# A gated two-layer residual block on one core: order of the first loads, banks for the transposed x1, order of the rounding steps and of the last turn

## Chip, cores and metric

The kernel runs on one core of a Trainium2 chip. The metric is the device time of one execution in microseconds, lower is better. Three executions of the kernel before took 127.76, 127.91 and 128.01 us, a median of 127.91. All times of the trace are us from the start of its span.

## What is computed

x is [32, 32, 256] in float32 (32 samples of 32 channels), `itok` holds one index of 0 to 7 per sample. Cut to what matters:

```python
def reference(x, itok, w0, Wg, Wu, Wd, Ag, Bg, Au, Bu, Ad, Bd):
    x = x + jnp.einsum('bct,bcd->bdt', x, w0[itok])           # first layer
    def lora(x, W, A, B):                                     # per sample: its own A and B
        return jnp.einsum('bsd,df->bsf', x, W) + jnp.einsum(
            'bsr,brf->bsf', jnp.einsum('bsd,bdr->bsr', x, A[itok]), B[itok])
    h = jax.nn.silu(lora(x, Wg, Ag, Bg)) * lora(x, Wu, Au, Bu)  # 256 -> 1024
    return x + lora(h, Wd, Ad, Bd)                              # 1024 -> 256, rank 16
```

## The kernel before

The 1024 tokens (sample, channel) are cut into eight groups of 128 tokens, four samples each; four groups make a half of 512 tokens, and the kernel goes through the halves one after the other (`u` = 0, 1). All products of the second layer are made three times: each operand is split into a rounded part (`_hi`, made by ScalarE with a copy to fp32r) and a rest (`_lo`, made by VectorE as the difference), and TensorE adds hi x hi, lo x hi and hi x lo in PSUM. Each engine has a program of its own, written out in order by hand, and the engines meet at semaphores. There is no planner.

*First layer.* A group's x (128 x 256) is multiplied with a block diagonal matrix made of its samples' w0 plus the identity. `diagonal` copies four 32 x 32 blocks to their places, even groups on VectorE, odd ones on GpSimd; the block's number is read from the indices into a register (`adapters`). `l0(g)` (L472) makes the product, which leaves x1 transposed in PSUM (`x1T_ps`), two banks (`gate_ps[0]`, `gate_ps[1]`) in turn. ScalarE copies it to SBUF as `xT` (`x1_out`, L338), then rounds `xT` to `xs_hi` (`x1_hi`, L342), and VectorE makes `xs_lo` (`x1_lo`, L665). `l0` of groups 2 and 3 waits until the bank's last content is copied. Groups 4 to 7 follow in the second layer of the first half (`L0_AFTER`).

*Ranks in.* For two groups at a time (`h` = 0 to 3, 256 tokens) `rank_in` (L485) multiplies x1 with the A of all eight adapters (12 matmuls of 256 columns), VectorE keeps the rows of the own adapter with a mask (`ranks_place`, L681; the mask `table_own` is made once by `table_mask`), ScalarE rounds (`ranks_hi`, L352) and VectorE makes the rest (`ranks_lo`, L691). A itself is split once (`a_round`, `a_rest`).

*Tiles.* For each of eight tiles `t` of 128 of the 1024 columns, `main` makes the product with Wg or Wu (6 matmuls of 512 columns, two banks each), and `ranks` adds B times the ranks (3 matmuls). Tile `j` counts over both halves, 18 matmuls each. In the first half ScalarE and VectorE split W's and B's columns two tiles ahead (`weight_hi`, `weight_lo`, `b_round`, `b_rest`). `silu` (ScalarE), `hidden` (VectorE, times up), `hidden_hi` and `hidden_lo` make the hidden layer. Wd comes into the place of W's first half behind tile 3 and is split in `wd_round` and `wd_rest` at the tiles 6 and 7, together with Ad and Bd of groups 0 and 1 (`ad_round`, `ad_rest`, `bd_round`, `bd_rest`).

*Second layer.* `down(g)` adds, for one group, the residual (two transposes of `xT`) and eight tiles of three matmuls of 320 columns: Wd's 256 and the group's own Ad's 64, side by side in `wdx`. VectorE spreads the ranks (`rank_place`), TensorE turns them (`rank_turn`, L585) during the next group, ScalarE and VectorE split them (`rank_hi`, `rank_lo`), `rank_out` (L592) multiplies with Bd, ScalarE copies the result out (`final`) and SP stores it. The own Ad of a group is gathered by GpSimd (`gather_ad`), the own Bd by SP's DMAs (`gather_bd`), each two or four groups ahead. `RANKS_AFTER` puts `rank_in(2)` behind group 1 and `rank_in(3)` behind group 3. For the last group the last three tiles are made with Ad's columns first and Wd's after them, into another bank (`last_y`), so that the last ranks are turned meanwhile.

*Queues.* SP issues, in this order: the indices, x of groups 0 and 1, x of 2 and 3, half of Wg's and of Wu's first columns, B, the other W, B, Ad, x of 4 to 7, the gathers of Bd, Wd. ScalarE issues w0, A, the other halves of Wg and Wu and the indices for all partitions before its table load.

Of the kernel before, what the change touches and what calls it, by code (L numbers as in the profile page):

```python
# [5 lines left out]
F32 = mybir.dt.float32  # L6
# [7 lines left out]
def cond_resid_kernel(nc, x, idx, w0, Wg, Wu, Wd, A_in, B_all, A_down, out):  # L14
# [27 lines left out]


# [3 lines left out]
    with ExitStack() as ctx:  # L47
# [66 lines left out]
        x_in = [sem(f"x_in{i}") for i in range(3)]  # L114
# [76 lines left out]

        def x1T_ps(g):
            return gate_ps[g % 2][:, 0:D].rearrange("p (k t) -> p k t", k=K)
# [14 lines left out]
        X_LOADS = [slice(0, 2), slice(2, GU), slice(GU, G)]  # L208
        X_AT = [slice(0, 2), slice(2, GU), slice(0, GU)]
# [21 lines left out]
        def _(sp):  # L231
            sp.dma_start(idx_i[:], idx.partition_broadcast(1)).then_inc(idx_in, 16)
            load_x(sp, 0)
            load_x(sp, 1)
# [13 lines left out]
            load_x(sp, 2)  # L248
# [79 lines left out]
        def _(act):  # L328
            act.dma_start(w0_rep[:], w0).then_inc(w0_in, 16)
            act.dma_start(a_raw[:], A_in).then_inc(a_in, 16)  # L330
            load_w(act, Wg, 0, 1)
            load_w(act, Wu, 0, 1)
            act.dma_start(idx_all[:], idx.partition_broadcast(P)).then_inc(idx_all_in, 16)
# [8 lines left out]
            def x1_hi(g):  # L342
                act.wait_ge(xT_ready, g + 1)
                act.activation(xs_hi[:, :, group(g)], xT[:, g], ACT.Copy).then_inc(x1_hi_ready, 1)

            def a_round():
                act.wait_ge(a_in, 16)
                for m in range(2):
                    act.activation(a_hi[:, m], a_raw[:, m].rearrange("p n k r -> p k n r"), ACT.Copy
                                   ).then_inc(a_hi_ready, 1)  # L350
# [70 lines left out]
            b_round(0)  # L421
            ranks_hi(1)
            weight_hi(0, 1)
            weight_hi(1, 1)
            b_round(1)
            for j in range(KK):
# [5 lines left out]
                if j >= KK - 2:  # L432
                    wd_round(j - (KK - 2))
                    ad_round(j - (KK - 2))
                    bd_round(j - (KK - 2))
                hidden_hi(j)
            for u in range(U):
                if u:
                    ranks_hi(RANKS_AFTER[GU - 1])
                    for j in range(KK, J):  # L440
                        if j == KK:
                            rank_hi(GU - 1)
                            final(GU - 1)
# [412 lines left out]
```

## Time and profile before

| | |
|---|---|
| median of 3 runs | 127.91 us |
| the profiled execution | 128.09 us, its span 126.3 us |
| busy share: TensorE, VectorE, ScalarE, GpSimd | 92%, 50%, 45%, 12% |
| granted TensorE clock | 1.00 in every slice |
| busy share of the DMA engines in 3 to 18 us | 0.96 to 1.08 |

| load | queue, issued at | KB | us to landing |
|---|---|---|---|
| w0 | ScalarE, 0.75 | 128 | 2.1 |
| A | ScalarE, 1.15 | 256 | 4.1 |
| x, groups 0 and 1 | SP, 1.17 | 256 | 4.3 |
| x, groups 2 and 3 | SP, 1.6 | 256 | 6.1 |
| Wg, other half | ScalarE, 1.65 | 256 | 5.8 |
| Wg | SP, 2.14 | 256 | 7.0 |
| Wu, other half | ScalarE, 2.15 | 256 | 6.8 |
| Wu | SP, 2.65 | 256 | 8.2 |
| indices for all partitions | ScalarE, 2.67 | 16 | 8.5 |
| B, eight loads | SP, 3.13 to 6.8 | 64 each | 5.9 the last |

A row of the timeline gives the start, the length, the engine, the line and what is written from what, with the count where several are merged; the bracket names how long the engine stood idle before it and what ended that. Matmuls overlap: the length of one holds its way through the array, and the distance of two starts is what it costs. A landing time counts from the issue. The chain that ended last is TensorE for 78% of the span.

### The profile page before, as it was taken

Reading aid. Unit: us, or ns where it says so; the run is one execution under the profiler, and the core shown is the slowest. Engines: PE = TensorE matmul, PEld = TensorE weight load, DVE = VectorE, ACT = ScalarE, POOL = GpSimd, SP = SyncE. Lnnn points to the kernel's source line nnn. Section 1 sums busy time; section 2 is a strip of 40 time slices with the busy share of each in tenths; the row PEclk is TensorE's granted clock in tenths of the full one; section 3 lists DMA queues with packets and bytes.
Section 4 is the critical chain, followed back from the end, with each engine's and each line's share of the span. In section 5 each row is a group of like instructions: output and inputs, shape, how many; then the busy total and the mean of one; then the engine's idle time right before and its main releaser. Section 6 shows DMA issues by size and latency. Waiting matters only on the chain.

```text
span 126.3 us, 2011 instructions
## 1 busy us (share of the span) xinstructions
PE 115.9 (92%) x639; PEld 102.0 (81%) x639; DVE 63.6 (50%) x141; ACT 56.9 (45%) x114; POOL 15.2 (12%) x56
## 2 busy tenths in 40 slices
PE   6776989999999998999979999999999999979871
PEld 6775958888888887999969888888888889978860
DVE  4642998868976698434173645432244232141411
ACT  0475687855686568243455353232223311044120
POOL 3532006300000013403030304000000000000000
PEclk9999999999999999999999999999999999999999
DMA  3999995118000000001020210000000000010111
GB/s 60 305 327 269 298 309 151 42 41 314 22 0 0 3 0 26 21 0 61 22 77 11 73 52 0 0 5 0 0 0 0 0 0 0 0 47 0 42 42 44
DMA packets 6556, 8.40 MB, mean 67 GB/s; under 512 B 1298, under 2 KB 4498, under 8 KB 6546
## 3 DMA queue, kind: packets, MB, share of 16 engines
q1 hardware_dynamic: 5826, 7.34, 19.9%
q10 hardware_dynamic: 720, 0.93, 2.4%
q8 instruction: 5, 0.08, 0.3%
q14 instruction: 5, 0.04, 0.1%
HBM read 7.23 MB, written 1.05 MB: 66 GB/s over the span
## 4 chain that ended last, share of the span: by engine, by line
PE 78%; DVE 7%; ACT 7%; DMA 3%; issue 3%; SPq 0%; ACTq 0%
PE y_ps L571 7%; PE y_ps L573 6%; PE y_ps L572 6%; PE gate_ps L523 5%; PE gate_ps L525 5%; PE up_ps L525 5%; PE gate_ps L529 5%; PE up_ps L523 5%; PE up_ps L529 5%; DMA x_sb<-in_x 3%; PE gate_ps L541 3%; PE gate_ps L543 3%; PE gate_ps L542 3%; PE up_ps L543 3%; PE up_ps L542 3%; PE up_ps L541 3%
## 5 line engine op out<-in xcount | busy, mean ns | idle before, releaser
L571 PE MATMUL y_ps<-wdx,hT_hi 128*128 128x320 f32 (+1 forms) x64 | 20.9, 326 | 1.8 <-DVE wdx L714 1.4
L728 DVE TENSOR_TENSOR sg<-up_ps,sg 128x512 f32<-128x512 f32 x16 | 11.1, 692 | 21.9 <-PE up_ps L543 20.0
L389 ACT ACTIVATE sg<-gate_ps 128x512 f32<-128x512 f32 x16 | 9.6, 598 | 23.2 <-PE gate_ps L543 23.1
L573 PE MATMUL y_ps<-wdx,hT_lo 128*128 128x320 f32 (+1 forms) x64 | 19.7, 307 | 0.0
L572 PE MATMUL y_ps<-wdx,hT_hi 128*128 128x320 f32 (+1 forms) x64 | 19.6, 307 | 0.0
L319 POOL COPY ad_grp<-ad_raw 128x128 f32 x32 | 10.3, 363 | 55.4 <-DVE wdx L714 48.1
L571 PEld LDWEIGHTS y_ps<-wdx,hT_hi 128*128 128x128 f32 x64 | 12.1, 189 | 2.7 <-ACT wdx L373 1.8
L732 DVE TENSOR_TENSOR hT_lo<-sg,hT_hi 128x512 fp32r<-128x512 f32 x16 | 11.1, 693 | 4.9 <-ACT hT_hi L395 4.9
L395 ACT ACTIVATE hT_hi<-sg 128x512 fp32r<-128x512 f32 x16 | 10.0, 626 | 6.1 <-DVE sg L728 6.1
L572 PEld LDWEIGHTS y_ps<-wdx,hT_hi 128*128 128x128 f32 x64 | 12.1, 189 | 0.0
L573 PEld LDWEIGHTS y_ps<-wdx,hT_lo 128*128 128x128 f32 x64 | 12.0, 188 | 0.0
L714 DVE TENSOR_TENSOR wdx<-ad_grp,wdx 128x512 fp32r<-128x512 f32 x8 | 5.5, 688 | 9.3 <-ACT wdx L373 9.3
L523 PE MATMUL up_ps<-xs_hi,w_hi 128*128 128x512 f32 x32 | 9.9, 392 | 0.0
L523 PE MATMUL gate_ps<-xs_hi,w_hi 128*128 128x512 f32 x32 | 9.9, 390 | 0.0
L525 PE MATMUL gate_ps<-xs_lo,w_hi 128*128 128x512 f32 x32 | 9.9, 390 | 0.0
L529 PE MATMUL gate_ps<-xs_hi,w_lo 128*128 128x512 f32 x32 | 9.9, 389 | 0.0
L525 PE MATMUL up_ps<-xs_lo,w_hi 128*128 128x512 f32 x32 | 9.9, 390 | 0.0
L529 PE MATMUL up_ps<-xs_hi,w_lo 128*128 128x512 f32 x32 | 9.8, 389 | 0.0
L358 ACT ACTIVATE w_hi<-w_raw 128x256 fp32r<-128x256 f32 x16 | 9.7, 650 | 0.0
L698 DVE TENSOR_TENSOR w_lo<-w_raw,w_hi 128x256 fp32r<-128x256 f32 x16 | 9.2, 611 | 0.0
L401 ACT ACTIVATE xd_hi<-side_ps 128x128 fp32r<-128x128 f32 x8 | 2.2, 278 | 12.2 <-PE side_ps L590 12.1
L751 DVE TENSOR_TENSOR xd_lo<-side_ps,xd_hi 128x128 fp32r<-128x128 f32 x8 | 2.3, 290 | 9.9 <-ACT xd_hi L401 9.9
(87 smaller groups left out, 210.3 us busy)
## 6 DMA issues: line engine op xcount, KB each, us to landing
b_raw<-in_B_all SPq DMA_DIRECT2D x16, 64.0 KB, 5.9
bd_raw<-in_B_all SPq DMA_DIRECT2D x32, 32.0 KB, 2.1
w_raw<-in_Wd SPq DMA_DIRECT2D x2, 512.0 KB, 3.9
out_dram<-out_sb SPq DMA_DIRECT2D x8, 128.0 KB, 1.7
w_raw<-in_Wg SPq DMA_DIRECT2D x3, 256.0 KB, 6.2
w_raw<-in_Wu SPq DMA_DIRECT2D x3, 256.0 KB, 7.5
x_sb<-in_x SPq DMA_DIRECT2D x2, 256.0 KB, 5.2
ad_raw<-in_A_down SPq DMA_DIRECT2D x1, 512.0 KB, 6.4
```

The source lines that it names most:

```text
L319: last = pool.tensor_copy(ad_grp[:, g % 2, :, s, :], ad_raw[:, bass.ds(ns[s], 1)].rearrange("p a t r -> p (a t) r"))
L358: act.activation(w_hi[:, m, t], w_whole(m, t), ACT.Copy).then_inc(w_hi_ready, 1)
L389: act.activation(sg[:, j % 2], gate_ps[j % 2][:], ACT.Silu).then_inc(silu_ready, 1)
L395: act.activation(hT_hi[:, j % KK], sg[:, j % 2], ACT.Copy).then_inc(hT_hi_ready, 1)
L523: pe.matmul(ps, w_hi[:, m, t, k], xs_hi[:, k], start=(k == 0), stop=False)
L525: pe.matmul(ps, w_hi[:, m, t, k], xs_lo[:, k], start=False, stop=False)
L529: pe.matmul(ps, w_lo[:, m, t, k], xs_hi[:, k], start=False, stop=False)
L571: pe.matmul(ps, hT_hi[:, t, group(g)], hi, start=(start and t == ts[0]), stop=False, skip_group_check=True)
L572: pe.matmul(ps, hT_hi[:, t, group(g)], lo, start=False, stop=False, skip_group_check=True)
L573: mm = pe.matmul(ps, hT_lo[:, t, group(g)], hi, start=False, stop=(stop and t == ts[-1]), skip_group_check=True)
L728: dve.tensor_tensor(sg[:, j % 2], up_ps[j % 2][:], sg[:, j % 2], ALU.mult).then_inc(h_ready, 1)
L732: dve.tensor_tensor(hT_lo[:, j % KK], sg[:, j % 2], hT_hi[:, j % KK].bitcast(F32), ALU.subtract).then_inc(hT_lo_ready, 1)
```

## The change

The loads of x are split in four: group 0, group 1, groups 2 and 3, groups 4 to 7. SP sends group 0 behind the indices; ScalarE sends group 1 second, then the indices for all partitions, then A and W. The first four groups' x1 get a bank each (`y_ps[0]`, `y_ps[1]`, `gate_ps[1]`, `side_ps`), so `l0(0)` to `l0(3)` stand in a row without a wait for the bank; the warming matmuls write `gate_ps[0]`, and the three between the first groups go. `x1_hi` reads PSUM, `x1_lo` too, and the copy `x1_out` comes later, in the order 2, 3, 0, 1. A's two roundings stand between those of x1. `rank_in(0)` and `rank_in(1)` stand in a row. `ranks_of_first` replaces `ranks` in tiles 0 and 8: both products' terms with the rounded ranks first, those with the rest last. The gate's ranks go ahead of the up product in all other tiles. Wd is split at tiles 4 and 5, Ad and Bd of the first groups at 6 and 7. In the second layer (`second_layer`) the next group's Ad and the ranks in are split ahead of the turned ranks, Bd behind the final copy. The last turn stands ahead of the last two tiles.

```diff
+    WD_AT = [4, 5]
+    AD_AT = [6, 7]
...
+        x1T_banks = [y_ps[0], y_ps[1], gate_ps[1], side_ps] + [gate_ps[g % 2] for g in range(GU, G)]
+        OUT_ORDER = [2, 3, 0, 1, 4, 5, 6, 7]
+        def x1T_taken(g):
+            return OUT_ORDER.index(g) + 1
...
-        X_LOADS = [slice(0, 2), slice(2, GU), slice(GU, G)]
-        X_AT = [slice(0, 2), slice(2, GU), slice(0, GU)]
+        X_LOADS = [slice(0, 1), slice(1, 2), slice(2, GU), slice(GU, G)]
+        X_AT = [slice(0, 1), slice(1, 2), slice(2, GU), slice(0, GU)]
...
             sp.dma_start(idx_i[:], idx.partition_broadcast(1)).then_inc(idx_in, 16)
             load_x(sp, 0)
-            load_x(sp, 1)
+            load_x(sp, 2)
...
             act.dma_start(w0_rep[:], w0).then_inc(w0_in, 16)
+            load_x(act, 1)
+            act.dma_start(idx_all[:], idx.partition_broadcast(P)).then_inc(idx_all_in, 16)
             act.dma_start(a_raw[:], A_in).then_inc(a_in, 16)
             load_w(act, Wg, 0, 1)
             load_w(act, Wu, 0, 1)
-            act.dma_start(idx_all[:], idx.partition_broadcast(P)).then_inc(idx_all_in, 16)
...
+            def x1_hi(g):
+                act.wait_ge(x1T_done, g + 1)
+                act.activation(xs_hi[:, :, group(g)], x1T_ps(g), ACT.Copy).then_inc(x1_hi_ready, 1)
             def x1_out(g):
-                act.wait_ge(x1T_done, g + 1)
+                act.wait_ge(x1_lo_ready, g + 1)
                 act.activation(xT[:, g], x1T_ps(g), ACT.Copy).then_inc(xT_ready, 1)
...
-            x1_out(0)
             x1_hi(0)
-            x1_out(1)
+            a_round(0)
             x1_hi(1)
-            a_round()
-            x1_out(2)
+            a_round(1)
             x1_hi(2)
-            x1_out(3)
             x1_hi(3)
             weight_hi(0, 0)
+            weight_hi(1, 0)
             ranks_hi(0)
-            weight_hi(1, 0)
+            weight_hi(0, 1)
             b_round(0)
             ranks_hi(1)
-            weight_hi(0, 1)
+            x1_out(2)
             weight_hi(1, 1)
             b_round(1)
             for j in range(KK):
...
+                if j == 0:
+                    x1_out(3)
+                    x1_out(0)
+                if j == 1:
+                    x1_out(1)
+                if j in WD_AT:
+                    wd_round(WD_AT.index(j))
+                if j in AD_AT:
+                    ad_round(AD_AT.index(j))
+                    bd_round(AD_AT.index(j))
                 hidden_hi(j)
...
+            def second_layer(g):
+                for n in L0_AFTER.get(g - 1, ()):
+                    x1_hi(n)
+                if g + 1 < G:
+                    ad_round(g + 1)
+                for n in L0_AFTER.get(g - 1, ()):
+                    x1_out(n)
+                if g - 1 in RANKS_AFTER:
+                    ranks_hi(RANKS_AFTER[g - 1])
+                rank_hi(g - 1)
+                final(g - 1)
+                if g + 1 < G:
+                    bd_round(g + 1)
...
+            def ranks_of_first(j):
+                u = j // KK
+                both = [gate_ps[j % 2][:], up_ps[j % 2][:]]
+                pe.wait_ge(xt_hi_ready, 2 * (u + 1))
+                if u == 0:
+                    pe.wait_ge(b_hi_ready, 1)
+                for m in range(2):
+                    pe.matmul(both[m], b_hi[:, m, 0], xt_hi[:, m], start=False, stop=False)
+                if u == 0:
+                    pe.wait_ge(b_lo_ready, 1)
+                for m in range(2):
+                    pe.matmul(both[m], b_lo[:, m, 0], xt_hi[:, m], start=False, stop=False)
+                pe.wait_ge(xt_lo_ready, 2 * (u + 1))
+                for m in range(2):
+                    pe.matmul(both[m], b_hi[:, m, 0], xt_lo[:, m], start=False, stop=True
+                              ).then_inc((gate_done, up_done)[m], 1)
             def tile(j):
                 main(j, 0)
+                ranks(j, 0)
                 main(j, 1)
-                ranks(j, 0)
                 ranks(j, 1)
...
             warm(WARM)
-            l0(0)
-            warm(WARM_MORE)
-            l0(1)
+            for g in range(GU):
+                l0(g)
             warm(WARM_MORE)
             rank_in(0)
-            l0(2)
-            l0(3)
             rank_in(1)
...
-            down_tiles(g, last_y, WD, last_tiles, True, False)
+            down_tiles(g, last_y, WD, last_tiles[:1], True, False)
             rank_turn(g)
+            down_tiles(g, last_y, WD, last_tiles[1:], False, False)
             rank_out(g)
...
+            dve.wait_ge(idx_in, 16)
+            own_0 = adapters(ENG.DVE, 0)
             dve.wait_ge(dve_step, 4)
             dve.wait_ge(w0_in, 16)
...
-            dve.wait_ge(idx_in, 16)
-            diagonal(dve, 0, adapters(ENG.DVE, 0))
+            diagonal(dve, 0, own_0)
             diagonal(dve, 2, adapters(ENG.DVE, 2))
             x1_lo(0)
+            a_rest(0)
             x1_lo(1)
-            a_rest()
-            table_mask()
+            a_rest(1)
             x1_lo(2)
             x1_lo(3)
+            table_mask()
             ranks_place(0)
...
+            def second_layer(g):
+                rank_place(g - 1)
+                for n in L0_AFTER.get(g - 1, ()):
+                    x1_lo(n)
+                if g + 1 < G:
+                    ad_rest(g + 1)
+                if g - 1 in RANKS_AFTER:
+                    ranks_place(RANKS_AFTER[g - 1])
+                    ranks_lo(RANKS_AFTER[g - 1])
+                rank_lo(g - 1)
+                if g + 1 < G:
+                    bd_rest(g + 1)
```

## Rows read from the trace of the kernel before

**Rows 1.** The page's part 1: busy us, share of the span, instructions.
```profile
PE 115.9 (92%) x639; PEld 102.0 (81%) x639; DVE 63.6 (50%) x141; ACT 56.9 (45%) x114; POOL 15.2 (12%) x56
```

**Rows 2.** Timeline of the front, TensorE and ScalarE: start, length, what, idle before it.
```profile
1.07 3.80 PE L470 MATMUL side_ps<-pe_warm 128*128 128x128 f32 x18 [1.07 <-DVE pe_warm L652]
...
5.61 0.71 PE L482 MATMUL gate_ps<-w_diag,x_sb 128*128 128x128 f32 x4 [0.74 <-DMA x_sb<-in_x]
...
6.35 0.38 ACT L340 ACTIVATE xT<-gate_ps 128x256 f32<-128x256 f32 x1 [1.70 <-PE gate_ps L482]
...
8.23 0.71 ACT L349 ACTIVATE a_hi<-a_raw 128x256 fp32r<-128x256 f32 x2
...
16.12 0.63 ACT L354 ACTIVATE xt_hi<-xt 128x512 fp32r<-128x512 f32 x1 [0.79 <-DVE xt L686]
...
17.58 0.47 PE L541 MATMUL gate_ps<-xt_hi,b_hi 128*128 128x512 f32 x1 [0.57 <-DVE xt_lo L693]
...
19.04 0.62 PE L523 MATMUL gate_ps<-xs_hi,w_hi 128*128 128x512 f32 x2
```

**Rows 3.** DMA issues of the front, KB and us to landing; SP's gathers in the timeline.
```profile
x_sb<-in_x SPq DMA_DIRECT2D x1, 256.0 KB, 4.3
...
x_sb<-in_x SPq DMA_DIRECT2D x1, 256.0 KB, 6.1
...
a_raw<-in_A_in ACTq DMA_DIRECT2D x1, 256.0 KB, 4.1
...
w_raw<-in_Wu ACTq DMA_DIRECT2D x1, 256.0 KB, 6.8
...
w_raw<-in_Wu SPq DMA_DIRECT2D x1, 256.0 KB, 8.2
...
b_raw<-in_B_all SPq DMA_DIRECT2D x1, 64.0 KB, 5.9
...
14.69 12.77 SPq L259 DMA_DIRECT2D bd_raw<-in_B_all  x16
```

**Rows 4.** Windows: busy us of each engine, clock, DMA share, GB/s, in the tiles.
```profile
30.00:40.00 10.00, 10.00 (x46) 8.29 (x45) 7.04 (x15) 6.57 (x12) 0.00 (x0) 1.00 0.17 69
```

**Rows 5.** Timeline, end of the first tiles and groups 0 to 3.
```profile
47.62 0.38 PE L558 MATMUL y_ps<-ident,xT 128*128 128x128 f32 x2
...
48.72 1.23 DVE L709 TENSOR_TENSOR wdx<-w_raw,wdx 128x1024 fp32r<-128x1024 f32 x1
...
49.46 0.31 PE L573 MATMUL y_ps<-wdx,hT_lo 128*128 128x320 f32 x1
...
50.09 0.38 PE L571 MATMUL y_ps<-wdx,hT_hi 128*128 128x320 f32 x1 [0.32 <-DVE wdx L709]
...
52.20 1.09 PE L482 MATMUL gate_ps<-w_diag,x_sb 128*128 128x128 f32 x8
...
56.10 0.28 PE L597 MATMUL y_ps<-bd_grp,xd_hi 128*128 128x256 f32 x1
...
65.06 0.31 PE L573 MATMUL y_ps<-wdx,hT_lo 128*128 128x320 f32 x1
...
66.32 0.33 PE L590 MATMUL side_ps<-ident,xd 128*128 128x128 f32 x1 [0.94 <-DVE xd L744]
```

**Rows 6.** Timeline, the starts of group 5 and of group 6.
```profile
107.05 0.31 PE L573 MATMUL y_ps<-wdx,hT_lo 128*128 128x320 f32 x1
...
107.33 0.39 PE L571 MATMUL y_ps<-wdx,hT_hi 128*128 128x320 f32 x1
...
111.13 0.31 PE L573 MATMUL y_ps<-wdx,hT_lo 128*128 128x320 f32 x1
...
112.37 0.38 PE L571 MATMUL y_ps<-wdx,hT_hi 128*128 128x320 f32 x1 [0.71 <-DVE wdx L714]
```

**Rows 7.** Timeline, the tail.
```profile
121.50 0.38 ACT L463 ACTIVATE last_part<-y_ps 128x256 f32<-128x256 f32 x1
...
123.15 0.35 PE L597 MATMUL gate_ps<-bd_grp,xd_hi 128*128 128x256 f32 x1 [0.78 <-DVE xd_lo L751]
```

More of the change, by code:

```diff
@@ L113, in cond_resid_kernel @@
         w0_in = sem("w0_in")
-        x_in = [sem(f"x_in{i}") for i in range(3)]
+        x_in = [sem(f"x_in{i}") for i in range(4)]
         a_in = sem("a_in")
@@ L247, in _ @@
             sp.wait_ge(x1T_done, GU)
-            load_x(sp, 2)
+            load_x(sp, 3)
             sp.wait_ge(idx_in, 16)
@@ L431, in _ @@
                     b_round(j + 2)
[L432 to L435, printed above, removed]
-                hidden_hi(j)
[L437 to L443, printed above, removed]
-                        silu(j)
-                        if j == KK:
-                            ad_round(GU + 1)
-                            bd_round(GU + 1)
-                        hidden_hi(j)
-                for g in range(u * GU + 1, (u + 1) * GU):
-                    if g - 1 in L0_AFTER:
-                        for n in L0_AFTER[g - 1]:
-                            x1_out(n)
-                            x1_hi(n)
-                    rank_hi(g - 1)
-                    final(g - 1)
-                    if g + 1 < G:
-                        ad_round(g + 1)
-                        bd_round(g + 1)
-                    if g - 1 in RANKS_AFTER:
-                        ranks_hi(RANKS_AFTER[g - 1])
@@ L461, in _ @@
+            for g in range(1, GU):
+                second_layer(g)
+            ranks_hi(RANKS_AFTER[GU - 1])
+            rank_hi(GU - 1)
+            final(GU - 1)
+            for j in range(KK, J):
+                silu(j)
+                if j == KK:
+                    ad_round(GU + 1)
+                    bd_round(GU + 1)
+                hidden_hi(j)
+            for g in range(GU + 1, G):
+                second_layer(g)
             act.wait_ge(last_rank_done, 1)
@@ L512, in main @@
                 ps = (gate_ps, up_ps)[m][j % 2][:]
-                if t < 2:
-                    pe.wait_ge((xT_ready, xt_ready)[m], (GU * u + t + 3, 2 * u + t + 1)[m])
+                if t < 2 and m == 1:
+                    pe.wait_ge(xt_ready, 2 * u + t + 1)
+                elif t < 2:
+                    if j > 0:
+                        pe.wait_ge(xT_ready, x1T_taken((None, 2, 6, 7)[2 * u + t]))
                 else:
@@ L615, in next_set @@
                     rank_in(RANKS_AFTER[g])
-            for j in range(KK):
+            main(0, 0)
+            main(0, 1)
+            ranks_of_first(0)
+            for j in range(1, KK):
                 tile(j)
@@ L626, in _ @@
                     rank_out(g - 1)
-                    ranks(KK, 0)
-                    ranks(KK, 1)
+                    ranks_of_first(KK)
                     for j in range(KK + 1, J):
@@ L817, in _ @@
+            for g in range(1, GU):
+                second_layer(g)
+            rank_place(GU - 1)
+            ranks_place(RANKS_AFTER[GU - 1])
+            ranks_lo(RANKS_AFTER[GU - 1])
+            rank_lo(GU - 1)
+            for j in range(KK, J):
+                hidden(j)
+                if j == KK:
+                    ad_rest(GU + 1)
+                    bd_rest(GU + 1)
+                hidden_lo(j)
+            for g in range(GU + 1, G):
+                second_layer(g)
             rank_place(G - 1)
```

68 lines of the change are left out of this document (19 added, 49 removed).

## The prediction, made before the changed kernel was run

> **What bounds the kernel now.** The first view to read is the page's busy line: TensorE is busy for 115.9 of 126.3 us, the next engine for half of that [rows 1]. So TensorE's stream of matmuls is the clock of this kernel, and a change can win only where that stream stands still or where it starts late. The second view is the timeline of TensorE, read for a matmul that starts later than one spacing after the one ahead of it; the bracket names who released it. In a tile the matmuls of 512 columns follow each other at (47.62 - 19.04) / 7 / 18 = 0.227 us [rows 2, 5], and the down products of 320 columns at about 0.145 us. Read so, the loss lies in five places.
>
> 1. The front. The first multiplication with the scattered weights starts at 5.61, held by x; the groups 2 and 3 follow only behind the ranks of groups 0 and 1, as the program is written; the ranks of tile 0 start at 17.58, held by `xt_lo`; the second tile starts at 19.04 [rows 2]. That last number is the one to compare, because from it on TensorE runs without a gap until 49.5.
> 2. The last quarter of Wd, 49.46 to 50.09, which waits for its low part [rows 5]: 0.63 instead of 0.145, so 0.5 lost, and about 0.2 more behind it at the last tile, whose `hT_lo` stands behind that 1.23 us step on VectorE [rows 5].
> 3. The turn of group 2's ranks, 65.06 to 66.32 [rows 5]: 1.26 instead of 0.15, so 1.1 lost.
> 4. The start of group 6, 111.13 to 112.37, where a group without a wait takes 107.05 to 107.33 [rows 6]: 1.24 - 0.28 = 0.96 lost, held by Ad's low part. Group 7 repeats it 5.0 us later, so two of these, 1.9.
> 5. The tail: the last rank product starts at 123.15, 0.78 after TensorE's last work [rows 7].
>
> **The front, part by part.** What decides here is when loads land. x's first two groups land at 1.17 + 4.3 = 5.5, the next two at 1.6 + 6.1 = 7.7, A at 1.15 + 4.1 = 5.25, and Wu's halves at 2.15 + 6.8 = 9.0 and 2.65 + 8.2 = 10.85 [rows 3]. From 3 us on the DMA engines are full, so an order of loads only moves bytes past each other.
>
> Group 0 is now a load of half the size: it lands between half of 4.3 us after its issue and the whole of it, 3.3 to 5.5. The warming matmuls occupy TensorE until 1.07 + 3.80 = 4.87 [rows 2], so group 0 starts near 4.9, not 5.61. Groups 2 and 3 keep their place on SP's queue with 384 instead of 512 KB up to their end: between 5.5 (x's first load) and 7.7, by bytes 6.6. On ScalarE's queue A is passed by group 1 and the indices, 144 KB: between 5.25 and 8.95 (what landed from the fourth place before), by bytes 5.25 + 144 / 512 x 3.7 = 6.3. The indices' copy moves ahead of A and loses the late landing that table_own waited for. ScalarE issues one more load (0.46) ahead of its table load, which then ends near 5.1, before the first x1 is there.
>
> Then the groups run in a row: 4.9, 5.4, 6.6 and 7.1. Their rounding reads PSUM instead of SBUF, which takes the copy `xT` (0.38 [rows 2]) off the chain. The trace has no rounding from PSUM; its neighbours are that copy (0.38) and A's two roundings from SBUF (0.71 for both [rows 2]), so I take 0.4, and the bounds are worth 0.1 in all. A's two roundings of 0.4 stand between the x1 roundings: ScalarE is through with all four groups at about 8.5 (A 6.3, then five steps of 0.4). TensorE makes the ranks in of both pairs of groups from 8.2 to about 11.0, two blocks of twelve matmuls of 256 columns, 0.12 us each like a tile's at half its width.
>
> The next limit is a queue. ScalarE now has Wu's first rounding (0.65) ahead of the first pair's `xt_hi`, and Wu lands near 10.7 (10.85 before, with 128 KB less ahead on SP). Queued behind it are `ranks_hi(0)`, W's next rounding, B's rounding and `ranks_hi(1)`, and VectorE waits for each: Wu rounded 11.4, `xt_hi` 12.05, `xt_lo` 12.8, Wu's low part 13.4, second pair placed 14.1, its `xt_hi` 14.8, its `xt_lo` 15.55 (0.63 for a rounding [rows 2], 0.6 to 0.69 for VectorE's steps). B's last load, issued near 6.8, lands at 12.7 [rows 3] and fits in between. The new `ranks_of_first` starts at 14.85 instead of waiting for `xt_lo`; six matmuls with a first spacing of 0.31 end so that tile 1 starts at 16.3. Gain: 19.04 - 16.3 = 2.7. Bounds: if Wu and A cost nothing, B's landing at 12.7 still stands, with `xt_hi` of the second pair at 14.05 and tile 1 near 15.5, gain 3.5; if A lands at 8.95, all roundings move by 2.3 and the gain is 1.5; if x's third load and Wu are late together, about 1.0. I take 2.7.
>
> The indices' register load is moved ahead of `w0_one` on VectorE. It stands in the same 0.6 us stretch either way; between -0.1 and +0.3, hidden below the warming matmuls' end to within 0.1. I take zero.
>
> **The tiles.** The two copies that leave the front, and one each at tiles 0 and 1, add 0.38 each to ScalarE. In the middle of the tiles VectorE is busy for 7.04 of 10 us and ScalarE for 6.57 [rows 4], so a tile of 4.08 leaves 1.2 and 1.4 free. Moving Wd's steps to tiles 4 and 5 puts 1.23 into VectorE's 1.2: level to 0.3 behind per tile, and the two tiles behind them carry only Ad and Bd. TensorE needs what VectorE makes there one to two tiles later, so the cover is some 2 us; without it the cost would be the lag, 0.6. I take zero, and the whole 0.7 of place 2 as gain. Wd's transfers keep their place on SP behind sixteen gathers, which end at 14.69 + 12.77 = 27.5 [rows 3]; they land about 4 us later, at 31.5, and tile 4's step comes near 33. Putting the gate's ranks ahead of the up product changes no matmul; it only lets ScalarE start earlier.
>
> **The second layer.** The ranks in of groups 4 and 5 move a group earlier on VectorE and ScalarE, so that placing group 2's ranks finds VectorE free: gain 1.1 (place 3). The price is a longer line on ScalarE in groups 1 and 3: two roundings, Ad's rounding and two copies, 2 x 0.4 + 0.63 + 2 x 0.38 = 2.2, starting 0.7 after the first-layer product at 52.20, so done at 55.1; then the turned ranks' two steps of 0.3, done at 55.8. TensorE asks for them at 56.10 [rows 5]. It is covered, with 0.3 to spare. In groups 6 and 7 Ad's rounding now stands ahead of the turned ranks and no longer behind the group's final copy: it can start as soon as the group that last read the same columns is done, about four us before TensorE asks. Gain 1.9, and nothing else is late there.
>
> **The tail.** The last turn moves ahead of six of the nine last matmuls (0.12 each, 0.7). ScalarE's copy of the last part still ends at 121.88 [rows 7]; then `xd_hi` and `xd_lo` (0.3 each) end at 122.5 and the last product starts near 122.65 instead of 123.15: gain 0.5. What is late next is that copy, not TensorE.
>
> **Sum.** 2.7 + 0.7 + 1.1 + 1.9 + 0.5 = 6.9. The profiled execution took 128.09 us with a span of 126.3 [rows 1], so 121.2; the median of the runs is 0.18 below it, so I predict 121.0 us.
>
> **Rivals.**
> *The loads take the front's gain* (0.17). TensorE is ready early and waits for A or Wu on a full set of DMA engines. For it: A and Wu are passed by 144 KB, and ScalarE's queue is in order. Against: Wu's total of bytes ahead is the same. Gain there at most 1.0, so 122.5 to 123.7; I name 122.7. The Trainium skill ("DMA: Bandwidth & Descriptors", "Issuing engines are not separate DMA queues") says that loads issued from different engines run on the same 16 DMA engines and interleave, so that a second issuer saves issue time only; by that rule the move of group 1 to ScalarE's queue would give no bandwidth and this rival would be the likelier one.
> *The longer line on ScalarE comes late* (0.10). If the rounding or a hand-over is 0.1 longer at each of its steps, the 0.3 of cover is gone and the ranks of groups 0 and 2 come late by 0.5 to 1: the stall moves instead of going. Then 1.3 is lost, 122.3.
> *Slower: TensorE's clock* (0.03). The 18 warming records take 3.80 us, 0.21 each [rows 2], about twice what a later one takes, though the profile grants 1.00 in that stretch; so they look like the lower of the two levels, 1.2 GHz, and from 5.6 on the spacing is that of 2.4 GHz. The change takes the matmuls between the first groups away, and TensorE stands idle from about 5.9 to 6.6 and before the ranks. Were the lower level granted there and kept, a tile would cost 4.08 more. It ends slower than before once 31 matmuls of 512 columns (6.9 / 0.227) run so. Against it: at group 2's turn it idled 0.94 us before [rows 5], and the matmuls behind kept their spacing. The Trainium skill ("TensorE: Matmul & The Clock Gate", on HAM oscillation) tells of an array that falls to half its clock in a DMA wait; no row here shows that.
> *My forecast* (0.70): its own range is 120.1 to 122.2.
>
> **How the numbers follow.** The front's upper bound gives 120.2, and 0.3 for steps that I left at zero gives 119.9 as the low end; the high end, 122.9, takes in the second rival and half of the first. 0.2% is 0.26 us, about what a measurement of this kernel can tell. All cases but the clock are faster by far more: faster 0.96, same 0.01, slower 0.03.
>
> **What would show it.** In the changed kernel's timeline: tile 1's first matmul at 16.3 (15.5 to 18); x's third load and A landing before 7; ScalarE idle ahead of Wu's first rounding until near 10.7; no gap on TensorE from tile 1 to the end of group 0, none at group 2's turn and none at groups 6 and 7; the last product 0.5 earlier against its neighbours. It is wrong if TensorE waits for `xd_lo` in groups 1 or 3, if tile 1 starts after 18, or if a tile's spacing is above 0.227.

## The result, and the profile after

The changed kernel takes 124.06 us (median of four runs, 123.61 to 125.10) beside 127.96 for the kernel before on the same chip: a ratio of 0.9696 [0.9622, 0.977]. It is faster, by 3.9 us, where 6.9 were predicted; the time is 1.2 us above the predicted range. Every ratio leaves out the runs that fell into a disturbed state, while the medians in us are of all runs.

One cut shows where the rest went. Page of the changed kernel, part 1, and its timeline of TensorE at the first matmul of tile 1 and at the first matmul of the last rank product:

```profile
PE 114.7 (94%) x633; PEld 101.7 (83%) x633; DVE 63.6 (52%) x141; ACT 56.7 (47%) x114; POOL 14.9 (12%) x56
...
19.13 0.61 PE L545 MATMUL gate_ps<-xs_hi,w_hi 128*128 128x512 f32 x2
...
118.71 0.36 PE L634 MATMUL gate_ps<-bd_grp,xd_hi 128*128 128x256 f32 x1 [0.15 <-DVE xd_lo L788]
```

Before, tile 1 started at 19.04 [rows 2] and the last rank product at 123.15 [rows 7], 104.11 us apart. Now it is 118.71 - 19.13 = 99.58. So 4.53 us were won behind tile 1, where 0.7 + 1.1 + 1.9 + 0.5 = 4.2 were predicted, and nothing ahead of it (-0.09), where 2.7 were. The traced execution is the fastest of the four (123.61), so the traces differ by a little more than the medians. The predicted part of the kernel that failed is the front alone.

Timeline of the front of the changed kernel, TensorE and ScalarE, the rows that answer to [rows 2]:

```profile
1.07 4.21 PE L489 MATMUL gate_ps<-pe_warm 128*128 128x128 f32 x18 [1.07 <-DVE pe_warm L690]
...
5.07 1.25 PE L501 MATMUL y_ps<-w_diag,x_sb 128*128 128x128 f32 x8
...
5.88 0.38 ACT L351 ACTIVATE xs_hi<-y_ps 128x256 fp32r<-128x256 f32 x1 [0.80 <-PE y_ps L501]
...
7.29 0.71 PE L501 MATMUL gate_ps<-w_diag,x_sb 128*128 128x128 f32 x4 [0.97 <-DMA x_sb<-in_x]
...
10.02 0.42 ACT L359 ACTIVATE a_hi<-a_raw 128x256 fp32r<-128x256 f32 x1 [3.75 <-DMA a_raw<-in_A_in]
...
13.90 0.66 ACT L368 ACTIVATE w_hi<-w_raw 128x256 fp32r<-128x256 f32 x1 [1.64 <-DMA w_raw<-in_Wu]
...
17.64 0.50 PE L573 MATMUL gate_ps<-xt_hi,b_hi 128*128 128x512 f32 x1 [0.53 <-ACT xt_hi L364]
```

The first two groups start at 5.07 without a wait between them (4.9 predicted), group 2 at 7.29 (6.6). Then the bracket at 10.02 tells the story: ScalarE stood idle for 3.75 us, and A released it, not TensorE and not x. It stood idle again, 1.64, for Wu. The loads on ScalarE's queue, in the DMA issues of the same kernel (KB each, us from issue to landing; the issues are at 1.65 for the indices, 2.13 for A and 3.10 for Wu):

```profile
a_raw<-in_A_in ACTq DMA_DIRECT2D x1, 256.0 KB, 7.9
...
w_raw<-in_Wu ACTq DMA_DIRECT2D x1, 256.0 KB, 10.8
...
idx_all<-in_idx ACTq DMA_DIRECT2D x1, 16.0 KB, 5.3
```

A lands at 2.13 + 7.9 = 10.0 and this half of Wu at 3.10 + 10.8 = 13.9; before it was 5.25 and 9.0 [rows 3]. Are the DMA engines full at that time, as the first rival has it? The DMA view of the stretch 4.0 to 4.8, first of the kernel before (packets and bytes of all queues, then each queue: packets, MB, share of 16 engines; q10 is ScalarE's, q1 SP's):

```profile
DMA packets 271, 0.31 MB, mean 384 GB/s; under 512 B 30, under 2 KB 212, under 8 KB 271
...
q1 hardware_dynamic: 197, 0.19, 66.5%
q10 hardware_dynamic: 74, 0.12, 41.1%
```

and of the changed kernel:

```profile
DMA packets 88, 0.06 MB, mean 71 GB/s; under 512 B 37, under 2 KB 87, under 8 KB 88
...
q1 hardware_dynamic: 56, 0.05, 34.1%
q10 hardware_dynamic: 32, 0.00, 2.7%
```

They are not full, they stand: 71 GB/s instead of 384, and in the next 0.8 us 44 instead of 310. ScalarE's queue moves 32 small packets that come to less than 0.01 MB. These are the indices for all partitions, 32 indices of 4 bytes to each of 128 partitions, so 128 pieces of 128 bytes. The packets themselves take little: 2.7% of 16 engines' 0.8 us, some 11 ns each (an estimate from this row). SP's queue, which has no small pieces, moves 0.05 MB instead of 0.19. The two kernels differ in the order of all these loads, so how much of the fall is the small load's is read below, from the runs without it.

Nor is it the number of pieces. x's group 1 and w0, on the same queue, go to 128 partitions too, 1 KB to each. DMA view of the changed kernel in 1.6 to 2.4, ScalarE's queue:

```profile
q10 hardware_dynamic: 133, 0.13, 65.8%
```

So 133 packets of about 1 KB passed in the 0.8 us in which, later, 32 small ones did.

Behind tile 1, the rows that answer to [rows 5] and [rows 7]: timeline of the changed kernel, TensorE from the residual to group 3, and ScalarE's copy in the tail:

```profile
47.70 0.38 PE L595 MATMUL y_ps<-ident,xT 128*128 128x128 f32 x2
...
51.44 1.10 PE L501 MATMUL gate_ps<-w_diag,x_sb 128*128 128x128 f32 x8
...
55.34 0.28 PE L634 MATMUL y_ps<-bd_grp,xd_hi 128*128 128x256 f32 x1
...
65.89 0.28 PE L634 MATMUL y_ps<-bd_grp,xd_hi 128*128 128x256 f32 x1
...
117.69 0.38 ACT L482 ACTIVATE last_part<-y_ps 128x256 f32<-128x256 f32 x1
```

None of TensorE's rows has a bracket, and none has one from tile 1 (19.13) until the last rank product. The last quarter of Wd is there in time (51.44 - 47.70 = 3.74 where 52.20 - 47.62 = 4.58 stood), and the ranks of groups 0 and 2 are there when they are asked for, at 55.34 and 65.89.

### The profile page after: what moved, and what is told of

It is laid out like the page before. It is cut to its first block, busy times and chain, and to the rows that moved or that the text cites. A ratio compares the mean times of both kernels' runs of the same rounds, so it can differ in the third digit from the quotient of the medians.

```text
span 121.8 us, 1997 instructions
## 1 busy us (share of the span) xinstructions
PE 114.7 (94%) x633; PEld 101.7 (83%) x633; DVE 63.6 (52%) x141; ACT 56.7 (47%) x114; POOL 14.9 (12%) x56
## 4 chain that ended last, share of the span: by engine, by line
PE 82%; DMA 9%; DVE 2%; ACTq 2%; ACT 2%; issue 1%
DMA w_raw<-in_Wu 9%; PE y_ps L610 8%; PE y_ps L609 8%; PE y_ps L608 8%; PE up_ps L547 6%; PE gate_ps L547 6%; PE gate_ps L551 6%; PE gate_ps L545 6%; PE up_ps L551 6%; PE up_ps L545 6%; PE up_ps L562 3%; PE gate_ps L562 3%; PE up_ps L561 3%; PE up_ps L560 3%; PE gate_ps L561 3%; PE gate_ps L560 3%
## 5 line engine op out<-in xcount | busy, mean ns | idle before, releaser
L756 DVE SCALAR_TENSOR_TENSOR bd_grp<-bd_raw,is_lo,bd_grp 128x256 fp32r<-128x256 f32 x8 | 3.9, 482 | 8.8 <-ACT bd_grp L392 8.8
L551 PEld LDWEIGHTS up_ps<-xs_hi,w_lo 128*128 128x128 f32 x32 | 5.9, 188 | 1.7 <-DVE w_lo L735 0.5
L417 ACT ACTIVATE out_sb<-y_ps 128x256 f32<-128x256 f32 x7 | 2.7, 384 | 9.6 <-PE y_ps L635 9.6
```

The lines of the kernel that those rows point to most:

```text
L551: pe.matmul(ps, w_lo[:, m, t, k], xs_hi[:, k], start=False, stop=False)
```

## The experiments

Three theories stood at the start. *Theory 1*: the indices' load of 128 small pieces holds the queues, and what is behind it, A and W, comes late; its narrow form blames the one address that all pieces read, its wide form small pieces anywhere. *Theory 2*: A and W are late by their order and the bytes ahead of them, small pieces or not (the first rival). *Theory 3*: part of the loss is TensorE's clock, which falls after the longer idle stretch. Each ratio is against the kernel before, on the same chip.

### The indices sent last

```diff
             load_x(act, 1)
-            act.dma_start(idx_all[:], idx.partition_broadcast(P)).then_inc(idx_all_in, 16)
             act.dma_start(a_raw[:], A_in).then_inc(a_in, 16)
             load_w(act, Wg, 0, 1)
             load_w(act, Wu, 0, 1)
+            act.dma_start(idx_all[:], idx.partition_broadcast(P)).then_inc(idx_all_in, 16)
```

> The changed kernel with one load moved: the indices for all partitions go last on ScalarE's queue again, behind Wu, as in the kernel before. Theory 1 (that load, 128 reads of the same 128 bytes, stalls the rings, and A and W stand behind it): the low stretch of the DMA engines at 4.0 to 5.6 us goes, A lands near 6.5 instead of 10.0, Wu's second half near 10.5 instead of 13.9, tile 1 starts at 16.5 to 17.5 instead of 19.1, time 1.6 to 2.6 us below the changed kernel. Theory 2 (A is late because x's group 1 and its bytes stand ahead on this queue): A lands at 9 or later, tile 1 within 0.5 of 19.1.

122.58 us, ratio 0.9553 [0.9523, 0.9584]. A lands at 1.65 + 4.2 = 5.85 with the same group 1 of x ahead of it: passing the small pieces, not the bytes, brought it back. But tile 1 only moved to 18.35, where 16.5 to 17.5 was expected. DMA issue of A in this kernel (issued at 1.65), and its timeline, VectorE and TensorE:

```profile
a_raw<-in_A_in ACTq DMA_DIRECT2D x1, 256.0 KB, 4.2
...
12.64 0.19 DVE L715 TENSOR_TENSOR table_own<-idx_all,row_n 128x32 f32<-128x32 int32 x1 [3.91 <-DMA idx_all<-in_idx]
...
14.20 0.73 PE L551 MATMUL gate_ps<-xs_hi,w_lo 128*128 128x512 f32 x2 [1.92 <-DVE w_lo L735]
```

The indices are last now, at 12.6, and hold the mask, with it the ranks and, queued behind them on VectorE, Wu's and Wg's low parts. One load is needed early and harms what it passes.

### The indices sent early in the kernel before

```diff
             act.dma_start(w0_rep[:], w0).then_inc(w0_in, 16)
+            act.dma_start(idx_all[:], idx.partition_broadcast(P)).then_inc(idx_all_in, 16)
             act.dma_start(a_raw[:], A_in).then_inc(a_in, 16)
             load_w(act, Wg, 0, 1)
             load_w(act, Wu, 0, 1)
-            act.dma_start(idx_all[:], idx.partition_broadcast(P)).then_inc(idx_all_in, 16)
```

> The kernel before with that one load moved the other way: the indices for all partitions go second on ScalarE's queue, ahead of A. Theory 1: A lands at 7.5 to 9 instead of 5.25, the rounding of A and all behind it come late, tile 1 starts at 20 to 22 instead of 19.04, time 1 to 3 us above the kernel before. Theory 2: 16 KB more ahead of A are worth under 0.1 us, no difference.

128.61 us, ratio 1.0052 [1.0018, 1.0086], 0.5% slower, where 1 to 3 us were expected. This is the one edit alone: 16 KB pass A, and A lands at 1.6 + 6.9 = 8.5 instead of 5.25 [rows 3]. That confirms the late landing. Yet tile 1 starts only 0.53 later, at 19.57, and not because of A. Timeline of this kernel, ScalarE:

```profile
8.44 0.42 ACT L344 ACTIVATE xs_hi<-xT 128x256 fp32r<-128x256 f32 x1
...
8.76 0.70 ACT L349 ACTIVATE a_hi<-a_raw 128x256 fp32r<-128x256 f32 x2
```

A's rounding has no bracket: it follows x1's rounding at once, as it did at 8.23 in the kernel before [rows 2], so A's 3.25 us are hidden behind the work on x1. The 0.53 are x's: its first multiplication starts at 6.13 instead of 5.61, and all that follows is that much later.

### A in the second place

```diff
             act.dma_start(w0_rep[:], w0).then_inc(w0_in, 16)
-            load_x(act, 1)
-            act.dma_start(idx_all[:], idx.partition_broadcast(P)).then_inc(idx_all_in, 16)
             act.dma_start(a_raw[:], A_in).then_inc(a_in, 16)
+            load_x(act, 1)
             load_w(act, Wg, 0, 1)
             load_w(act, Wu, 0, 1)
+            act.dma_start(idx_all[:], idx.partition_broadcast(P)).then_inc(idx_all_in, 16)
```

> The changed kernel with ScalarE's loads in the order w0, A, x of group 1, Wg, Wu, indices. Theory 1: A lands near 5.3 as in the kernel before, x's group 1 near 6.5, and tile 1 starts within 0.5 of the run with the indices last, since Wu's landing comes later than both. Theory 2: A near 5.3 too, but tile 1 earlier than in the run with the indices last by 1 us or more. If the split of x itself slows the rings, A lands after 6.5 even here.

122.06 us, ratio 0.9535 [0.9503, 0.9567]; against the version with x ahead of A the intervals overlap. A lands at 5.05, the indices at 3.1 + 8.4 = 11.5, tile 1 starts at 17.20. Timeline of this kernel, VectorE:

```profile
11.49 0.20 DVE L715 TENSOR_TENSOR table_own<-idx_all,row_n 128x32 f32<-128x32 int32 x1 [2.59 <-DMA idx_all<-in_idx]
```

In the trace tile 1 is 1.15 earlier than in the kernel with the indices last, which is what theory 2 was to show. But the mask is made at 11.49 here and at 12.64 there, and in both tile 1 follows it by 5.71: the indices hold the chain again, and what moved is their landing, not A's. In the times the order of A, theory 2's point, is worth nothing that can be measured.

### Other small pieces in that place

The indices go last again; ahead of A goes a load of the same form, 128 bytes to each partition, but of 128 different rows of w0, into a tile that nobody reads.

```diff
             load_x(act, 1)
-            act.dma_start(idx_all[:], idx.partition_broadcast(P)).then_inc(idx_all_in, 16)
+            act.dma_start(dummy[:], w0[:, 0, :]).then_inc(dummy_in, 16)
             act.dma_start(a_raw[:], A_in).then_inc(a_in, 16)
             load_w(act, Wg, 0, 1)
             load_w(act, Wu, 0, 1)
+            act.dma_start(idx_all[:], idx.partition_broadcast(P)).then_inc(idx_all_in, 16)
```

> The changed kernel with a load of the same form, 128 partitions of 128 bytes, in the indices' place ahead of A, but from 128 different rows (of w0, into a tile that nobody reads); the indices go last. Theory 1 in its narrow form (the same address read 128 times is what stalls): as the run with the indices last, A lands near 6.5. In its wide form (128 small pieces are what stalls, wherever they lie): as the changed kernel, A lands near 10, tile 1 near 19.1.

125.32 us, ratio 0.9749 [0.9696, 0.9802]. A lands at 2.1 + 7.4 = 9.5, against 5.85 without the small load; timeline, ScalarE:

```profile
9.51 0.42 ACT L362 ACTIVATE a_hi<-a_raw 128x256 fp32r<-128x256 f32 x1 [2.97 <-DMA a_raw<-in_A_in]
```

So the wide form holds: pieces of 128 bytes do it, wherever they read. The same 16 KB in larger pieces were not tried. The Trainium skill ("DMA: Bandwidth & Descriptors", "Why small descriptors are slow (HBM only)") names a fixed cost per packet and 32 bytes of description for each; the direction agrees, but by its example (11 cycles where 8 carry data) 128 packets, eight for each of 16 engines, would cost well under 0.1 us (an estimate from the page). The measured 3.65 us between these two landings is far more. Over all traces with x ahead of A, A lands at 5.85 to 7.25 in the four without a small load between and at 8.4 to 10.3 in the five with one, so even the least difference is 1.15. Tile 1 starts at 21.33 in this kernel, later than expected (19.1), as the indices, now last, land at 14.9 and hold the mask.

This kernel also shows the clock rival, in small. Windows of it (stretch, us, TensorE's busy time and count, granted clock, DMA share, GB/s):

```profile
16.00:17.00 1.00, 0.57 (x2) 0.99 1.07 213
17.00:18.00 1.00, 1.00 (x4) 0.50 1.10 203
18.00:19.00 1.00, 1.00 (x4) 0.50 1.06 231
19.00:20.00 1.00, 1.00 (x4) 0.50 1.07 238
20.00:21.00 1.00, 1.00 (x5) 0.80 1.09 243
21.00:22.00 1.00, 1.00 (x6) 1.00 1.00 301
```

and its timeline of TensorE:

```profile
16.43 0.78 PE L554 MATMUL gate_ps<-xs_hi,w_lo 128*128 128x512 f32 x2 [2.05 <-DVE w_lo L738]
...
19.56 0.63 PE L576 MATMUL gate_ps<-xt_hi,b_hi 128*128 128x512 f32 x1
...
19.99 0.58 PE L576 MATMUL up_ps<-xt_hi,b_hi 128*128 128x512 f32 x1
...
20.65 0.40 PE L580 MATMUL up_ps<-xt_hi,b_lo 128*128 128x512 f32 x1
...
20.88 0.39 PE L583 MATMUL gate_ps<-xt_lo,b_hi 128*128 128x512 f32 x1
```

After an idle of 2.05 us the clock is granted at 0.50, 1.2 GHz, and the spacing of matmuls of 512 columns is 0.43 instead of 0.23, until about 20.4. That loses 3 x 0.5 + 0.2 = 1.7 us of TensorE's work, but only part of it is paid: tile 1 follows the mask (14.87) by 6.46 us, 0.75 more than the 5.71 above.

### The changed kernel again, and with more warming

The second of these has seven more warming matmuls behind the first layer.

```diff
-    WARM, WARM_MORE = 9, 3
+    WARM, WARM_MORE = 9, 10
```

> The changed kernel as it is, once more, for its spread: the first four executions took 123.61 to 125.10 us with a mean granted clock of 0.998 down to 0.972. Theory 3 (TensorE's idle stretch of 1.6 us ahead of the ranks in, where it waits for A, lets the granted clock fall behind it, in some executions): the times again spread over 1 us and go with the clock, and a trace with a mean clock under 0.99 shows 0.50 in a stretch after the idle one, in the front. Rival: the spread is in the landing of loads alone; then the clock stays at 1.00 in the front of every trace.

> The changed kernel with 10 instead of 3 warming matmuls between the first layer's products and the ranks in: TensorE works through its wait for A, and nothing else is changed. Theory 3: the mean clock is 0.99 or more in all executions, the spread closes, and the median is 0.4 to 0.8 us below the changed kernel's, near 123.5. Rival: the spread stays and the median is the changed kernel's, within 0.2.

Again as it is: 123.49 us (122.85 to 124.94), ratio 0.9602 [0.957, 0.9635], clock 1.00 in its trace; A landed at 2.1 + 7.3 = 9.4 and tile 1 started at 18.86. With more warming: 122.55, ratio 0.9558 [0.9514, 0.9601]; there A happened to land at 8.4 and tile 1 started at 17.62. The intervals overlap, and landing times differ by more than the effect, so whether warming helps stays open; one of its six executions still had a mean clock of 0.970, at 126.83 us. In the first four runs of the changed kernel the longest time goes with the lowest clock: 123.61 us at a mean clock of 0.998, 123.84 at 0.983, 124.27 at 0.984, 125.10 at 0.972. It is not the whole spread: the repeat has five executions at 0.997 to 1.00 that differ by 1.0 us.

### No load of the indices at all

If the small load is the cause, taking it away has to give back the predicted front. The indices that SP already loads to one partition are copied to a row of a zeroed tile, and TensorE multiplies this with ones, which puts them on all partitions. VectorE makes the mask from that product, now ahead of its work on x1 (at 5.70), so the mask waits for no late load.

```diff
-            act.dma_start(idx_all[:], idx.partition_broadcast(P)).then_inc(idx_all_in, 16)
...
+            pe.wait_ge(idx_row_ready, 1)
+            pe.matmul(up_ps[1][:, 0:S], ones[:], idx_row[:], start=True, stop=True).then_inc(idx_all_in, 1)
...
+            dve.tensor_copy(idx_row[0:1], idx_i[:]).then_inc(idx_row_ready, 1)
```

> The changed kernel without the load of the indices for all partitions: a matmul of a row of indices with ones spreads them over the partitions, ahead of the first layer. The loads on ScalarE's queue are w0, x of group 1, A, Wg, Wu. Theory 1 in its wide form (128 pieces of 128 bytes slow both queues and hold what stands behind them): A lands near 5.9 as in the run with the indices last, the mask no longer waits for a late load, and tile 1 starts at 15.8 to 17.0, as was predicted for the change (16.3); time 120.5 to 121.7. Theory 2: A after 9, tile 1 near 19.

121.24 us, ratio 0.9439 [0.94, 0.9478]: times the 127.96 of the first comparison, 120.8, beside the predicted 121.0. Timeline of the front:

```profile
6.75 0.42 ACT L360 ACTIVATE a_hi<-a_raw 128x256 fp32r<-128x256 f32 x1 [0.38 <-DMA a_raw<-in_A_in]
...
11.24 0.66 ACT L369 ACTIVATE w_hi<-w_raw 128x256 fp32r<-128x256 f32 x1 [1.37 <-DMA w_raw<-in_Wu]
...
14.97 0.50 PE L574 MATMUL gate_ps<-xt_hi,b_hi 128*128 128x512 f32 x1 [0.53 <-ACT xt_hi L365]
...
16.47 0.62 PE L546 MATMUL gate_ps<-xs_hi,w_hi 128*128 128x512 f32 x2
```

A at 6.7 (6.3 predicted for the change), Wu at 11.2 (10.7), the ranks at 14.97 (14.85), tile 1 at 16.47 (16.3). The DMA engines in the two stretches of 0.8 us of above, 4.0 to 4.8 and 4.8 to 5.6, in this kernel:

```profile
DMA packets 180, 0.26 MB, mean 325 GB/s; under 512 B 22, under 2 KB 84, under 8 KB 180
...
DMA packets 58, 0.10 MB, mean 125 GB/s; under 512 B 9, under 2 KB 9, under 8 KB 58
```

So with this order of loads the small one takes the traffic from 325 to 71 GB/s and from 125 to 44; the second stretch is slow without it too, and why stays open. SP's queue moves 0.14 MB in these 1.6 us here. Over all kernels that build on the change it moves 0.14 to 0.36 MB without a small load in front and 0.07 to 0.15 with one: it may be slowed as well, but that is not shown. And from Wu's rounding to tile 1 it is 16.47 - 11.24 = 5.23; in the changed kernel 19.13 - 13.90 = 5.23 as well, and 18.86 - 13.62 = 5.24 when it ran again. So in these kernels tile 1 follows Wu's landing, and the lost 2.66 us are Wu's: 13.90 - 11.24 = 2.66. A, at 10.02, is not the one that decides, as ScalarE was done with it and waited 1.64 for Wu. The same kernel with A ahead of group 1 of x tests that A has room:

```diff
             act.dma_start(w0_rep[:], w0).then_inc(w0_in, 16)
-            load_x(act, 1)
             act.dma_start(a_raw[:], A_in).then_inc(a_in, 16)
+            load_x(act, 1)
```

> As the run without the load of the indices, with A ahead of x's group 1 on ScalarE's queue. Theory 1: A near 5.1, group 1 near 4.5 to 6; the front's next limit is Wu's landing (10.2 in the run with A second), so no more than 0.3 us apart from the run without the load, on either side: 120.3 to 121.7. Theory 2: 1 us or more below it.

121.47 us, ratio 0.9443 [0.9407, 0.9478], the same. A lands at 4.5, 2.2 earlier, and Wu's rounding stands at 11.91, tile 1 at 17.16: 5.25 apart again.

### The back half alone, and Wd at its old tiles

The first is the kernel before with the change's tiles, second layer and tail, and the front untouched. The second is the changed kernel with one number put back.

```diff
-    WD_AT = [4, 5]
+    WD_AT = [6, 7]
```

> The kernel before with the change's back half alone: Wd split at tiles 4 and 5, the gate's ranks ahead of the up product, Ad and the ranks in split ahead of the turned ranks, the last turn moved up; loads, banks and the first rounding are those of before. If the places behind tile 1 bring what the traces of the two kernels show, the time is 4.5 us below the kernel before (my prediction's terms: 4.2) and the front is as before, tile 1 near 19.0. Rival: part of the gain behind tile 1 needs the new front; then it is under 4.

> The changed kernel with one part undone: Wd is split at tiles 6 and 7 again, together with Ad and Bd. By my third term it loses 0.7 us against the changed kernel: TensorE waits for the low part of Wd's last quarter, 0.5, and at the last tile, 0.2. Rival: the gate's ranks ahead of the up product have given ScalarE an earlier start, so that the wait is already gone without the move: 0 to 0.2.

The back half alone: 123.83 us, ratio 0.9646 [0.9618, 0.9674], 4.4 us of gain beside the 4.2 predicted for these four terms, and between the two ratios of the whole change (0.9696 and 0.9602). So the front half of the change, as it stands, brings nothing that these runs can tell. Timeline of TensorE, tile 1 and the last rank product:

```profile
20.70 0.62 PE L529 MATMUL gate_ps<-xs_hi,w_hi 128*128 128x512 f32 x2
...
120.31 0.36 PE L606 MATMUL gate_ps<-bd_grp,xd_hi 128*128 128x256 f32 x1 [0.15 <-DVE xd_lo L761]
```

The traced execution is the slowest of five (125.22) and its front is long, but from tile 1 on it takes 99.61, as the whole change does (99.58): what is won there needs no new front.

Wd at tiles 6 and 7: 124.48 us, ratio 0.9703 [0.9674, 0.9733]. From tile 1 to the last product it is 120.09 - 19.89 = 100.20, 0.62 longer than 99.58. Timeline of TensorE in group 0:

```profile
50.31 0.31 PE L610 MATMUL y_ps<-wdx,hT_lo 128*128 128x320 f32 x1
50.72 0.38 PE L608 MATMUL y_ps<-wdx,hT_hi 128*128 128x320 f32 x1
...
51.96 0.31 PE L610 MATMUL y_ps<-wdx,hT_lo 128*128 128x320 f32 x1
52.32 0.38 PE L608 MATMUL y_ps<-wdx,hT_hi 128*128 128x320 f32 x1
```

0.41 and 0.36 instead of 0.145 each: the two stalls are back, the first of them smaller than the 0.63 of before [rows 5]. The times do not settle it, as the kernel with tiles 4 and 5 took 123.49 to 124.06 on other chips. By chance its trace holds a clock case that costs nothing. Windows of the front:

```profile
7.00:8.60 1.60, 0.00 (x0) 0.91 0.96 349
8.60:10.00 1.40, 1.37 (x6) 0.50 1.07 350
10.00:12.00 2.00, 2.00 (x13) 0.57 1.08 231
```

x's third load came at 8.63 after 2.54 idle, and TensorE ran at half its clock to about 11.7; tile 1 still stands 19.89 - 14.66 = 5.23 behind Wu's rounding. Half the clock cost nothing here, because Wu's landing held tile 1 and not TensorE.

### Beyond the change: ScalarE's order

Without the load, the first pair's rounded ranks still stand behind Wu's rounding on ScalarE. Both kernels start from the one without the load; the second adds its edit to the first's.

```diff
             weight_hi(0, 0)
-            weight_hi(1, 0)
             ranks_hi(0)
+            weight_hi(1, 0)
```

> The run without the load of the indices, with the first pair's rounding of the ranks in ahead of Wu's rounding on ScalarE, so that it doesn't stand behind Wu's landing. If that queue holds the front (TensorE waits 0.48 for Wu's low part and 0.53 for the second pair), the first wait goes and tile 1 starts 0.3 to 0.7 earlier than 16.5; B's landing, for which ScalarE waited at 13.35, is the next limit. Rival: B's landing sets it anyway, within 0.2.

120.67 us, ratio 0.9398 [0.9372, 0.9425]: the best version seen, though its interval overlaps that of the kernel without this edit. In its trace tile 1 starts at 16.93 and not before 16.47, as was expected; x's third load came late there (8.19). So that this edit helps is not shown. The second puts the other pair's ranks ahead of B's rounding too, on both engines:

```diff
-            weight_hi(0, 1)
-            b_round(0)
             ranks_hi(1)
+            b_round(0)
+            weight_hi(0, 1)
```

> As the run before in this list, and the second pair's rounding ahead of B's as well, with VectorE's rest of it ahead of B's rest: neither stands behind a load that lands later. If B's landing is the limit, tile 1 starts at 15.8 to 16.1 and the time is 0.2 to 0.4 below that run; if not, the same within 0.2.

121.00 us, ratio 0.9437 [0.9412, 0.9461]: no gain. In its timeline TensorE now waits for B's rounding, which the edit put behind the ranks, and tile 1 starts at 17.50 (15.8 to 16.1 expected):

```profile
15.87 0.47 PE L574 MATMUL gate_ps<-xt_hi,b_hi 128*128 128x512 f32 x1 [0.42 <-ACT b_hi L373]
```

## Why the prediction was wrong, step by step

**The step that failed** is a landing time in the front: "On ScalarE's queue A is passed by group 1 and the indices, 144 KB: between 5.25 and 8.95 [...], by bytes 5.25 + 144 / 512 x 3.7 = 6.3", and with it "Wu lands near 10.7". A landed at 10.0, outside its bounds, and Wu's half on ScalarE's queue at 13.9. I priced the indices by their 16 KB, when what they cost is the size of their pieces, 128 bytes. 128 KB of x in pieces of 1 KB, ahead of A on the same queue, let it land at 5.85 to 7.25; with the 16 KB between them it landed at 8.4 to 10.3. The row that warned stood in the load table: the indices landed at 2.67 + 8.5 = 11.2, 2.2 us behind the load ahead of them on their queue. Sent last they delayed no load behind them, so no row of before had the price. "Wu's total of bytes ahead is the same" was the argument against the rival, and it was an argument about bytes too. It also looked at SP's half of Wu, while ScalarE's half became the later one: 13.9 against 2.56 + 7.6 = 10.2 in the changed kernel, and without the indices still 11.2 against 9.5.

**The rest of the front held.** From Wu's rounding to tile 1 the prediction had 16.3 - 10.7 = 5.6 and the traces have 5.23. The rounding from PSUM takes 0.38 (0.4 taken). With the small load gone, the chain of A, Wu, the ranks and tile 1 comes out within 0.6 us at each point, the total at the forecast.

**The rivals.** The first named the right symptom, but too small a price (122.7, and up to 123.7; the front's whole gain went) and another mechanism: engines that are full. They ran at 71 and 44 GB/s. The high end of the range, "the second rival and half of the first", comes to 121.0 + 1.3 + 0.85 = 123.15 and not 122.9; the result lies above both. What the Trainium skill says of interleaving ("DMA: Bandwidth & Descriptors", "Issuing engines are not separate DMA queues") fits one pair of traces: in the kernel before with the indices sent early, x on SP's queue came later too, 6.13 instead of 5.61. The second rival did not come: the ranks of groups 0 and 2 are not waited for. The third came in some executions and in small, for some 3 us and not for a tile after tile; "no row here shows that" was true of before and is no longer true with the trace of the load of other small pieces, so the Trainium skill's fall of the clock in a DMA wait ("TensorE: Matmul & The Clock Gate", "HAM oscillation") agrees with it. No version of the change was slower than before.

**Behind tile 1**, each term from the same rows of both traces:

| term | predicted | measured |
|---|---|---|
| Wd's place, residual to the next first-layer product | 0.7 | 4.58 - 3.74 = 0.84 |
| group 2's turn, first-layer product to ranks in | 1.1 | (68.92 - 62.73) - (67.00 - 61.99) = 1.18 |
| Ad at groups 6 and 7, last product of a group to the third of the next | 1.9 | (112.73 - 111.13) - (109.86 - 109.20) = 0.94, and 0.95 at group 7: 1.89 |
| the tail | 0.5 | (123.15 - 120.69) - (118.71 - 116.89) = 0.64 |

The tail won more because `xd_hi` (117.95) starts before the copy ahead of it on ScalarE ends (117.69 + 0.38 = 118.07). For the price of Wd's earlier steps I took zero; putting them back lost 0.62 of the 0.7, so the price, if there is one, is near 0.1.

**What stays open.** What the small pieces wait for, and whether they slow the other queue, was not shown. Landing times of one and the same order differ by 1 to 2 us between executions, some of them on different chips (A at 8.4 to 10.3 behind the indices). How often the clock falls, and what would keep it from falling, wasn't settled; of the four kernels without the load one execution in 22 had a mean clock below 0.99, of the changed kernel four in ten.

## What to carry to other kernels

Price a load by the size of its pieces as well as by its bytes, and send one that is made of many small pieces last, or make its content on the chip; a small load that was harmless at the end of a queue can hold the loads behind it from the front. When a load is moved, ask of every load behind it on that queue who waits for it now: A came 3.25 us late in the kernel before and cost nothing there, and in the changed kernel it was Wu, two loads further back, that paid. Two marks of the same chain in each trace (here Wu's rounding and tile 1, 5.23 us apart) find the load that decides at once.

## What the runs showed of the hardware

A load of 128 pieces of 128 bytes, sent third on ScalarE's queue, made the load behind it late: it landed at 8.4 to 10.3 us in four traces with one address and at 9.5 with 128 different rows, for 5.85 to 7.25 in four traces without it. All queues together moved 71 and 44 GB/s in two stretches of 0.8 us behind it with the one address, 131 and 100 with the different rows, and 325 and 125 in the kernel without such a load. While it passed, the queue moved 32 packets in 0.8 us, where it had moved 133 of about 1 KB.

TensorE was granted 0.50 of its clock after idle stretches of 2.05 and 2.54 us, for some 3 us each time. In other traces it kept 1.00: through 0.97 and 1.62 in the profiled run of the changed kernel, and through 2.19 in the kernel with the ranks ahead of Wu's rounding.
